# Folding a phase through a tile of whole numbers

**Profile.** One profiled execution on the slowest core, in us unless ns is written; L12 is line 12 of the kernel. 1 busy time (PEld: TensorE's weight loads), 2 busy tenths in 40 slices (PEclk: granted clock), 3 DMA queues, 4 the chain that ended last, 5 costly groups with the idle time before them and its releaser, 6 DMA issues.

```text
span 158.9 us, 3147 instructions
## 1 busy us (share of the span) xinstructions
PE 142.8 (90%) x968; PEld 115.5 (73%) x968; DVE 92.8 (58%) x245; ACT 72.5 (46%) x158; POOL 72.4 (46%) x78
## 2 busy tenths in 40 slices
PE   1889899899979997999899899999999999999930
PEld 1754556666656566665756799999999999999920
DVE  0898899999999999996966122131312213131320
ACT  3038899885562647242432263434344343434300
POOL 7633000200068007822747704874636456488760
PEclk9999999999999999999999999999999999999996
DMA  4999999999961001162167799999989989891210
GB/s 137 261 334 266 275 286 253 284 237 197 368 216 37 21 26 57 34 85 66 38 173 228 166 249 326 229 250 295 261 209 268 209 245 231 227 240 28 20 17 0
DMA packets 24943, 29.19 MB, mean 184 GB/s; under 512 B 2125, under 2 KB 20818, under 8 KB 24928
## 3 DMA queue, kind: packets, MB, share of 16 engines
q1 hardware_dynamic: 19184, 25.57, 58.4%
q0 software_dynamic: 5552, 3.19, 13.7%
q10 hardware_dynamic: 192, 0.24, 0.6%
HBM read 17.10 MB, written 12.46 MB: 186 GB/s over the span
## 4 chain that ended last, share of the span: by engine, by line
PE 49%; issue 23%; POOL 10%; DVE 6%; ACT 5%; DMA 2%; POOLq 1%; DVEq 0%; ACTq 0%
PE bank L741 25%; PE bank L752 12%; POOL sorted_rows L287 6%; PE bank L661 3%; PE bank L648 2%; PE bank L649 2%; DMA xt<-x_in 2%; POOL rstd L279 2%; PE bank L735 1%; ACT r_abs L381 1%; DVE st L804 1%; PE bank L543 1%; POOL out L294 1%; POOLq L49 1%; ACT L350 1%
## 5 line engine op out<-in xcount | busy, mean ns | idle before, releaser
L741 PE MATMUL bank<-xT,w_up 128*128 128x128 f32 x352 | 45.1, 275 | 0.0
L741 PEld LDWEIGHTS bank<-xT,w_up 128*128 128x128 f32 x352 | 42.7, 192 | 0.0
L1068 DVE TENSOR_TENSOR hT<-sil,bank 128x512 f32<-128x512 f32 x22 | 15.1, 688 | 45.9 <-PE bank L741 45.9
L338 POOL DMA_INDIRECT out<-ys,xs x19 | 29.7, 1561 | 24.5 <-DMA xs<-sorted_rows 16.4
L279 POOL TENSOR_TENSOR rstd<-vpe,minus_half 128x4 f32<-128x4 f32 x4 | 4.2, 1046 | 43.6 <-DVE vpe L915 43.6
L752 PE MATMUL bank<-w_down,hT 128*128 x176 | 23.3, 276 | 0.0
L752 PEld LDWEIGHTS bank<-w_down,hT 128*128 128x128 f32 x176 | 21.4, 192 | 0.2 <-issue 0.2
L287 POOL DMA_INDIRECT sorted_rows<-pay,pos_i x16 | 18.2, 1138 | 6.2 <-issue 4.3
L419 ACT ACTIVATE sil<-bank 128x512 f32<-128x512 f32 x16 | 9.6, 597 | 24.6 <-PE bank L649 24.6
L501 ACT ACTIVATE sil<-bank 128x512 f32<-128x512 f32 x22 | 13.1, 597 | 14.4 <-PE bank L741 14.4
L661 PEld LDWEIGHTS bank<-w_e,hT 128*128 128x128 f32 x128 | 15.8, 191 | 4.5 <-DVE hT L986 3.6
(11 more groups left out here) (145 smaller groups left out, 197.0 us busy)
## 6 DMA issues: line engine op xcount, KB each, us to landing
w_up<-w_ff_in SPq DMA_DIRECT2D x22, 512.0 KB, 4.5
sorted_rows<-zrow SPq DMA_DIRECT2D x1, 7670.0 KB, 37.4
w_down<-w_ff_in SPq DMA_DIRECT2D x1, 1792.0 KB, 41.0
xs<-sorted_rows SPq DMA_DIRECT2D x22, 65.0 KB, 3.6
xt<-x_in SPq DMA_DIRECT2D x4, 256.0 KB, 4.5
out<-xt SPq DMA_DIRECT2D x4, 256.0 KB, 4.0
out<-y POOLq DMA_DIRECT2D x4, 256.0 KB, 8.2
w_e<-w_ff_in SPq DMA_DIRECT2D x1, 768.0 KB, 6.6
```

The costliest lines, as they stand in the source:

```text
L338: pool.indirect_dma_start(out, token(t), ys[:, t, :], None, bounds_check=TOKENS - 1, oob_is_err=False, compute_op=ALU.add).then_inc(added, 16)
L741: last = mm(bank[2 * q + m][:, k * P:(k + 1) * P], w_up[:, n, at:at + P], xT[:, q, :], start=True, stop=True)
L1068: dve.tensor_tensor(hT[:, q, :], sil[:, q, :], bank[2 * q + 1][:], ALU.mult).then_inc(dh, 1)
```

**Timings so far.**

- median of 3 runs (lowest to highest): 161.06 us (160.77 to 161.92)
- profiled execution: its time / its span: 160.6 us / 158.9 us
- granted TensorE clock, mean: 0.991
- TensorE busy: 142.8 us (90% of the span)
- VectorE busy: 92.8 us (58%)
- ScalarE busy: 72.5 us (46%)
- GpSimd busy: 72.4 us (46%)
- chain that ended last: TensorE 49%, issue 23%, GpSimd 10%, VectorE 6%, ScalarE 5%

**Computes.**

```python
dt = softplus((x @ W_dt1 + b_dt1) @ W_dt2 + b_dt2)
omega = omega_base * dt
phi = cumsum(omega, axis=1)
content = Bm * x
cphi, sphi = cos(phi), sin(phi)
memory_real = cumsum(content * cphi, axis=1)
memory_imag = cumsum(content * sphi, axis=1)
retrieved = Cm * (memory_real * cphi + memory_imag * sphi)
y = retrieved @ W_out + b_out + D * x
...
out = x + sum over 2 of 8 experts: gate[e] * ((silu(x @ W1[e].T) * (x @ W3[e].T)) @ W2[e].T)
```

**Change tried.** One tile of 32-bit whole numbers, `whole`, takes the place of the two tiles of scaled phase, `kph` and `tph`. One scaling writes it, so that its output is converted to a whole number. The difference then scales the phase itself and takes the whole number off, which turns the sign of `nf`; the scale of the sine is turned with it.

```diff
-        r_abs, kph, tph, naf, ret = (sb(n, [P, SEQ]) for n in ("r_abs", "kph", "tph", "naf", "ret"))
+        r_abs, naf, ret = (sb(n, [P, SEQ]) for n in ("r_abs", "naf", "ret"))
+        whole = sb("whole", [P, SEQ], I32)
...
-                act.activation(waves[:, b, 0, :], nf[:, b % 2, :], ACT.Sin, scale=-TWO_PI).then_inc(sin_done, 1)
+                act.activation(waves[:, b, 0, :], nf[:, b % 2, :], ACT.Sin, scale=TWO_PI).then_inc(sin_done, 1)
...
-                act.activation(tph[:], cum[:, b % 2, :], ACT.Copy, scale=turn[:, 0:1])
-                act.activation(kph[:], cum[:, b % 2, :], ACT.Identity, scale=turn[:, 0:1], bias=magic[:, 0:1]).then_inc(scaled_done, 1)
+                act.activation(whole[:], cum[:, b % 2, :], ACT.Copy, scale=turn[:, 0:1]).then_inc(scaled_done, 1)
...
-                dve.tensor_scalar(tph[:], cum[:, b % 2, :], turn[:, 0:1], None, ALU.mult)
-                rounded = mark(dve.tensor_scalar(kph[:], cum[:, b % 2, :], turn[:, 0:1], MAGIC, ALU.mult, ALU.add))
+                rounded = mark(dve.tensor_scalar(whole[:], cum[:, b % 2, :], turn[:, 0:1], None, ALU.mult))
...
-                dve.scalar_tensor_tensor(out=nf[:, b % 2, :], in0=kph[:], scalar=MAGIC, in1=tph[:],
-                                         op0=ALU.subtract, op1=ALU.subtract).then_inc(nf_done, 1)
+                dve.scalar_tensor_tensor(out=nf[:, b % 2, :], in0=cum[:, b % 2, :], scalar=turn[:, 0:1], in1=whole[:],
+                                         op0=ALU.mult, op1=ALU.subtract).then_inc(nf_done, 1)
```

**Outcome.** New time over old: 0.9953, so close to no change.

The changed kernel takes 160.15 us (median of 13 runs, 159.89 to 160.70) beside 160.98 us for the kernel before (median of 13 runs, 160.39 to 161.92). The ratio is 0.9953, with a 95% interval of 0.9939 to 0.9967: 0.76 us faster by that ratio, between 0.53 and 0.98 (the two medians lie 0.83 us apart).

What follows compares the result with a forecast made beforehand. The prediction took the chain of waits through VectorE's scalings and difference as the bound, with the expert stage bound by TensorE. It summed 0.4 + 0.2 = 0.6 us to 160.5 us, 8 chances in 10 between 159.6 and 161.6 us.

Steps and rivals of the forecast that it cites:

- First fold: First of VectorE's two folds: one scaling less moves the difference forward 0.41 us, ScalarE follows almost wholly; gain 0.4 us.
- Second fold: VectorE's second fold loses 0.4 us, but the normalisation behind it waits for GpSimd's power; little more than 0.2 us passes.
- Third and fourth batch: ScalarE does the scalings there; one goes, but right behind ScalarE idles 0.83 us for TensorE; counted as nothing.
- The price of whole numbers: Cost of writing or reading whole numbers in the folds, which the prediction could not read from the profile.
- conversion runs at the pace of the difference: In the folds' chain: conversion takes 0.70 us, not 0.41 to 0.49; each fold gains about 0.2 us, sum 0.4 us.
- reading whole numbers doubles it: Strongest way to slower: difference 0.7 us longer in four VectorE folds, 2.8 us, about 163.2 us; slower by over 1%: 0.07.
- the expert stage starts earlier by as much: VectorE, busy 31.82 of 33 us between 35 and 68 us, keeps its early lead; the TensorE-bound expert stage gains it.

**Why the prediction was right.**

The prediction was 160.5 us, a gain of 0.6 us within 1%, and the range held. The main cause of the measured 0.76 us (0.53 to 0.98) is the VectorE scaling that left the folds of the first two batches. With these folds alone changed the kernel took 160.25 us, with the folds of ScalarE's two batches alone 161.26 us; the old and the changed kernel, run beside these two and like them with more filler matmuls for TensorE at the start, took 161.13 and 160.33 us. With the removed scaling put back, its output unused, the changed kernel went from 160.19 to 161.21 us. That the sum came so near is partly luck: the lead on VectorE was smaller than forecast (0.38 us at the first expert tile in place of 0.6), and the time fell by more than the lead. Point by point:

- **First fold, 0.41 us predicted, 0.33 us measured.** The path was right: the scalings and the difference stand in line on VectorE, ScalarE follows at once, and the next running sum comes 10.87 in place of 11.20 us behind the first. The size was off because the difference was taken as unchanged. It went from 0.69 to 0.75 us, since its factor is now a column with one value for each partition. With a constant in its place, and whole numbers still read, it took 0.69 us.
- **Second fold, "little more than 0.2 us" predicted, 0.14 us measured.** The wait was named rightly: the normalisation behind the fold waits for a power on GpSimd, which ends at 29.05 us, and starts at 29.09 us, 0.12 us after the fold was done. The size was misread: before, the power ended at 29.79 us and the normalisation started at 29.97, which leaves 0.18 us and not over 0.2, and 0.04 us of it goes between the end of the power and the start. The dearer difference does not show here, the wait hides it.
- **Third and fourth batch, nothing predicted.** ScalarE's saved scaling did turn into idle time, 1.53 us in place of 0.83 in front of its next operation, which waits for TensorE. Missed was VectorE's own part: with the folds of these batches changed the first expert tile comes 0.06 to 0.07 us later, read between the traces with and without them, which fits the dearer difference.
- **The price of whole numbers.** The doubt was that conversion runs at the pace of the difference, or that reading whole numbers doubles it (which would have given 163.3 us by its own terms, 160.5 + 2.8, where 163.2 was written). Neither: the scaling took 0.48 to 0.49 us with whole numbers as with floats, and the difference 0.69 us with either when its factor was a constant. The Trainium skill, "VectorE: DVE Perf Modes", section "What auto-detection actually checks", lists a faster mode for operations with a single source that asks for source and destination in SBUF and for outermost dimensions that are even or equal, and names no element type for that mode; the 0.48 us on either side agree.
- **What brought the total back up was not foreseen.** The step "the expert stage starts earlier by as much" counted one microsecond of lead as one of time. In the first trace of each kernel that holds: from the first expert tile to the end of the span the old and the changed kernel both took 69.9 us. The medians fell by more. Of the gain, about 0.2 us lies outside the profiled span: it was 1.91 to 2.00 us (medians) in the kernel before, 1.75 us in the changed one, and 1.96 us again with the scaling put back. The rest of the gain is in the span, whose median went from 159.0 to 158.4 us, against the 0.38 us of lead.

Not settled is what remains in the span, 0.2 us by these medians and 0.15 us by the means over all runs of kernels with and without the second scaling (0.53 us apart). In two of the four traces with the old VectorE folds TensorE waits 0.8 and 0.9 us for the rows of the fifth expert tile, in none of the seven with the changed folds (one of them with the scaling put back) by more than 0.1 us. With the rows asked for ahead of the weights the spans lay 0.35 us apart (158.85 and 158.50), about the lead; but that edit gained the old kernel only 0.15 us, inside its interval. With the scaling put back the median of the span rose by 0.85 us, while in the two traces the lag of 0.57 us cost 0.5 us of span, without such a wait. Nor did any run show what the chip does in the 0.2 us outside the span.

**What to carry to other kernels.**

Folding by one conversion and one difference saves a scaling. Here that was worth time in the batches that VectorE scales and none in those that ScalarE scales, and the whole-number tile cost nothing on VectorE. Price the operation that takes over the factor: at 128x512 it ran 0.06 us longer with a column than with a constant. Which way the conversion rounds, no run here shows. Count a lead from a point ahead of the change, since profiles of two runs differed by 0.4 us at their start alone, two of the same kernel too (14.09 and 14.53 us), and look at once for the wait on another engine that takes its end away. When the medians move by more than the lead in the traces, compare the spans and the time outside them over all runs before looking for a mechanism: one trace is one draw.

**What the runs showed of the hardware.**

- A column of factors made VectorE's 128x512 operations 0.06 us longer: 0.75 and 0.69 us for the difference, 0.48 and 0.42 us for the scaling. The formula for a sum of two float tiles in the Trainium skill, "VectorE: DVE Perf Modes", section "The TRN2 errata", (N + 151) / 0.96 ns, gives 0.691 us for 512 columns; that is the time with a constant.
- The time outside the span fell by about 0.2 us in the median with two VectorE instructions fewer (1.91 to 2.00 us before, 1.75 us after), and rose again with two that do nothing useful (1.96 us). The four kernels without them stay within 1.69 to 1.80 us in all of their 55 runs; with them single runs lie anywhere from 1.68 to 2.10 us. Why is open.
- TensorE's first transposes ran at about half speed in some profiles and not in others, with a granted clock of 1.00 (2.4 GHz) printed for both. Before them it had worked through the same twelve fillers in 2.93 us (0.24 us each; ten later ones took 1.28 us) and stood idle for 0.90 us. The kernel before and, below it, the changed one:

```profile
4.46 2.93 PE L530 MATMUL bank<-ident 128*128 128x128 f32 x12
8.29 2.36 PE L535 MATMUL bank<-ident,xn 128*128 128x128 f32 x8 [0.90 <-DVE xn L817]
```
```profile
4.32 2.93 PE L530 MATMUL bank<-ident 128*128 128x128 f32 x12
8.16 0.66 PE L535 MATMUL bank<-ident,xn 128*128 128x128 f32 x4 [0.91 <-DVE xn L817]
9.41 0.66 PE L535 MATMUL bank<-ident,xn 128*128 128x128 f32 x4 [0.59 <-DVE xn L817]
```

Eight took 2.36 us there and four 0.66 us here. Of the 0.41 us by which the running sum came earlier in the one profile 0.14 us were there before the fillers (4.46 and 4.32 us); the transposes and the projection behind them fit the rest. More filler ahead did not make the kernel faster.
